# An audio tower with a mixture of experts: matrix work on 64x64 tiles, two loads held back, fills moved

## The edit

Block-diagonal 128x128 matmuls become matmuls on the four 64x64 quarters of the array: `up` (now without the split into high and low parts), the projections, and the centring of the three norms, which is now a product with the matrix I - 1/64. `down` takes the hidden activations as the stationary operand and gives token-major rows, so that the gates are broadcast scalars: `spread` and its copies go, and `gather` brings the sum back to feature-major order at the end. The residual enters through `residual_rows`. The two projections of the first low-rank steps (w and a) take their token mixing in pre-scaled weights. Copies and moves that served the old layout go. The weights derived from others are made in a shorter `late_weights` that no longer needs the expert weights. All first loads are on one queue; `rest` and the expert weights are issued later, behind semaphores. The zero matmuls ahead of the convolution go, and three of 256 columns stand behind group 0's key norms.

```diff
...
             sp.dma_start(first[:], weights["first"]).then_inc(first_loaded, 16)
+            sp.dma_start(Q[0].xT, x[0]).then_inc(x_loaded[0], 16)
+            sp.dma_start(Q[1].xT, x[1]).then_inc(x_loaded[1], 16)
             sp.dma_start(front[:], weights["front"]).then_inc(front_loaded, 16)
-            sp.dma_start(Q[1].xT, x[1]).then_inc(x_loaded[1], 16)
+            sp.wait_ge(S[0]["x1_ready"], nth(0, "x1_ready"))
             sp.dma_start(rest[:], weights["rest"]).then_inc(rest_loaded, 16)
-            sp.dma_start(w_up, weights["up"].rearrange("p (e h) -> p e h", e=EXPERTS)).then_inc(up_loaded, 16)
-            sp.dma_start(select_loaded[0:HALF], weights["select"].rearrange("p (e h) -> p e h", e=EXPERTS)).then_inc(up_loaded, 16)
-            sp.dma_start(b_down[0:HALF, :], weights["b_down"]).then_inc(up_loaded, 16)
+            sp.wait_ge(S[0]["kt_ready"], nth(0, "kt_ready"))
+            sp.dma_start(w_up[:], weights["up"].rearrange("p (e h) -> p e h", e=EXPERTS)).then_inc(up_loaded, 16)
+            sp.dma_start(b_down[0:2 * EXPERTS, :], weights["b_down"]).then_inc(up_loaded, 16)
             store(0)
...
             def late_weights(q):
                 if q == 0:
-                    pe.wait_ge(up_loaded, 48)
-                    mm(bank(0, 0)[:, 0:P], bd[:, W_A1, :], bd[:, W_A2, :], start=True, stop=True)
+                    pe.wait_ge(front_loaded, 16)
+                    pe.wait_ge(zeroed, 2)
+                    for k in range(3):
+                        for a in range(2):
+                            mm(bank(0, 0)[dup[a], k * D:(k + 1) * D], turned[dup[a], k * D:(k + 1) * D], (centre, centre, sq[:, W_A2, :])[k][dup[a]],
+                               start=True, stop=True)
                     for a in range(2):
                         last = mm(bank(0, 1)[dup[a], 0:1], w_g2[:], keep[:, 1:2], start=True, stop=True)
-                    for e in range(EXPERTS):
-                        last = mm(bank(0, 1)[:, P + e:P + e + 1], w_up[0:D, e, :], vec[0:D, BETA:BETA + 1], start=True, stop=True)
                     last.then_inc(late_built, 1)
...
+            def centred(q, k, src, w, start=True, stop=True):
+                for c in range(NCH):
+                    for a, b in CROSS:
+                        last = mm(bank(q, k + a)[dup[b], c * D:(c + 1) * D], src[dup[a], chunk_b(c, b)], w[dup[a]], start=start and c == 0, stop=stop,
+                                  skip_group_check=True)
+                return last
+            def centre_h(q):
                 if q == 0:
                     pe.wait_ge(front_loaded, 16)
                 pe.wait_ge(S[q]["h_ready"], nth(q, "h_ready"))
-                turn(q, 2, Q[q].hT, "h_turned")
+                centred(q, 2, Q[q].hT, centre_8).then_inc(S[q]["norm_cent"], 1)
...
+            def project_early(q):
                 if q == 0:
-                    pe.wait_ge(late_built, 3)
-                pe.wait_ge(S[q]["mixed"], MIXED["w"])
-                project(q, 0, bd[:, W_W1, :], Q[q].xm[:, M_W, :], "w1_proj")
-            def project_a(q):
-                pe.wait_ge(S[q]["mixed"], MIXED["a"])
-                if q == 0:
-                    pe.wait_ge(w_built, 7)
-                project(q, 1, w_a[:], Q[q].xm[:, M_A, :], "a_proj")
-            def project_k(q):
+                    pe.wait_ge(late_built, 7)
+                pe.wait_ge(S[q]["x1_ready"], nth(q, "x1_ready"))
+                for p, src in enumerate((Q[q].x1_now, Q[q].x1_last)):
+                    for k in (1, 0):
+                        for a in range(2):
+                            b = a if k else 1 - a
+                            last = mm(filled(bank(q, k)[dup[b], :]), w_pair[dup[a], k, p, :], src[dup[a]], start=p == 0, stop=p == 1,
+                                      skip_group_check=True)
+                        if p == 1:
+                            last.then_inc(S[q][("w1_proj", "a_proj")[k]], 1)
...
+            def project_late(q):
                 pe.wait_ge(S[q]["mixed"], MIXED["k"])
-                project(q, 3, bd[:, W_K, :], Q[q].xm[:, M_K, :], "k_proj")
-            def project_w2(q):
                 pe.wait_ge(S[q]["w1_act"], nth(q, "w1_act"))
-                project(q, 0, bd[:, W_W2, :], Q[q].low_w, "w2_proj")
+                for a in range(2):
+                    last = mm(filled(bank(q, 3)[dup[a], :]), sq[dup[a], W_K, :], filled(Q[q].xm[dup[a], M_K, :]), start=True, stop=True)
+                last.then_inc(S[q]["k_proj"], 1)
+                for a in range(2):
+                    last = mm(filled(bank(q, 0)[dup[1 - a], :]), sq[dup[a], W_W2, :], filled(Q[q].low_w[dup[a], :]), start=True, stop=True)
+                last.then_inc(S[q]["w2_proj"], 1)
...
+            def residual_rows(q):
+                pe.wait_ge(S[q]["ogb_ready"], nth(q, "ogb_ready"))
+                centred(q, 0, Q[q].hT, centre, True, False)
+                centred(q, 0, Q[q].ogb, w_vo[:, 1, :], False, False)
...
+            def turn_xn(q):
+                pe.wait_ge(S[q]["norm_done"], NORMS["ln2"])
+                turn(q, 1, Q[q].cent, "xn_turned")
...
+            def up(q, e):
+                if e == 0:
+                    pe.wait_ge(S[q]["xn_ready"], nth(q, "xn_ready"))
+                    if q == 0:
+                        pe.wait_ge(up_loaded, 32)
+                else:
+                    pe.wait_ge(S[q]["act_done"], nth(q, "act_done", 2 * e - 1))
+                    if e == 1:
+                        pe.wait_ge(S[q]["top"], 1)
+                for a, b in CROSS:
+                    k = UP_BANKS[(2 * e + a) % len(UP_BANKS)]
+                    last = mm(bank(q, k)[dup[b], :], w_up[dup[a], e, b * HALF:(b + 1) * HALF], Q[q].xnT[dup[a], :], start=True, stop=True)
+                last.then_inc(S[q]["up_done"], 1)
+            def down(q, e):
+                pe.wait_ge(S[q]["act_done"], nth(q, "act_done", 2 * e + 2))
+                if e == 0:
+                    pe.wait_ge(S[q]["gates_ready"], nth(q, "gates_ready"))
+                else:
+                    pe.wait_ge(S[q]["gated"], nth(q, "gated", e))
+                for c in range(NCH):
+                    for a in range(2):
+                        for b in range(2):
+                            last = mm(bank(q, DOWN_BANK)[dup[b], c * P + a * D:c * P + a * D + D], Q[q].hid[e % HID_SLOTS][a][:, chunk_b(c, b)],
+                                      w_down[:, e, :], start=True, stop=True)
+                last.then_inc(S[q]["down_done"], 1)
...
-                pe.wait_ge(S[q]["gates_split"], nth(q, "gates_split"))
-                mm(bank(q, 1), b_high[0:HALF, :], Q[q].gT_split, start=True, stop=False)
-                mm(bank(q, 1), b_low[0:HALF, :], Q[q].gT_split, start=False, stop=True).then_inc(S[q]["bias_done"], 1)
...
+                pe.wait_ge(S[q]["gates_ready"], nth(q, "gates_ready"))
+                for b in range(2):
+                    mm(bank(q, b)[:, 0:NCH * HALF].rearrange("p (c t) -> p c t", c=NCH), b_down[0:2 * EXPERTS, :],
+                       fm(Q[q].gates_fm[0:2 * EXPERTS, :])[:, :, b, :], start=True, stop=False, skip_group_check=True)
+                pe.wait_ge(S[q]["og_summed"], nth(q, "og_summed"))
+                for b in range(2):
+                    mm(bank(q, b)[:, 0:NCH * HALF].rearrange("p (c t) -> p c t", c=NCH), w_o[:], fm(Q[q].og_sum[:])[:, :, b, :],
+                       start=False, stop=False, skip_group_check=True)
+            def gather(q, k):
+                src = (Q[q].acc, Q[q].product[:, (EXPERTS - 1) % 2, :])[k]
+                if k == 0:
+                    pe.wait_ge(S[q]["added"], nth(q, "added"))
                 else:
+                    pe.wait_ge(S[q]["gated"], nth(q, "gated"))
+                for c in range(NCH):
+                    for a, b in CROSS:
+                        last = mm(bank(q, b)[dup[a], c * HALF:(c + 1) * HALF], src[dup[b], c * P + a * D:c * P + a * D + D], eye64[dup[b]],
+                                  start=False, stop=k == 1, skip_group_check=True)
+                if k == 1:
+                    last.then_inc(S[q]["gathered"], 1)
...
-                mm(bank(q, 3), select[0:HALF, e, :], Q[q].gT_split, start=True, stop=True).then_inc(S[q]["spread_done"], 1)
...
             pe.wait_ge(zeroed, 1)
-            keep_warm(0, "start", 0)
             pe.wait_ge(first_loaded, 16)
-            keep_warm(0, "loaded", 0)
-            pe.wait_ge(w_built, 5)
             conv(0, 2, range(0, 3))
             conv(0, 0, range(0, 2))
+            conv(0, 2, range(3, 5))
             conv(0, 0, range(2, 4))
-            conv(0, 2, range(3, 5))
             conv(0, 1, range(0, 2))
             conv(0, 1, range(2, 4))
+            conv(1, 2, range(0, 3))
             conv(1, 0, range(0, 2))
+            centre_h(0)
+            late_weights(0)
             conv(1, 0, range(2, 4))
-            turn_h(0)
-            conv(1, 2, range(0, 3))
             conv(1, 2, range(3, 5))
             conv(1, 1, range(0, 2))
```

(117 more changed lines are left out.)

645 lines of the change are left out of this document (250 added, 395 removed).

## What the kernel has to compute

```python
h = relu(einsum('blfd,fd,fdk->blk', windows(x), filt, W) + b_k)            # 64 x 248 x 64
xr, xw, xk, xv, xa, xg = [x + (shifted(x) - x) * x_mix[i] for i in range(6)]   # x = layernorm(h)
r, k, v = xr @ W_r, xk @ W_k, xv @ W_v
w = DECAY_SCALE * sigmoid(tanh(xw @ A_w) @ B_w + b_w)
a = sigmoid(xa @ A_a @ B_a + b_a);  g = sigmoid(xg @ A_g) @ B_g
# per step: S = S*exp(w) + (S @ -kk)(kk*a)^T + v k^T;  o = S r
o = groupnorm(o) * gn_w + gn_b + sum(r * k * r_k) * v
h = h + (o * g) @ W_o
xn = layernorm(h) * gamma + beta
w_full = softmax over the top 2 of (xn @ Wr + br), 0 for the other experts
y = sum over e of (gelu(xn @ W1[e] + b1[e]) @ W2[e] + b2[e]) * w_full[e]   # W1: 64 x 128, W2: 128 x 64
out = h + y
```

## The kernel as it stood

| quantity | value |
|---|---|
| median of 3 runs | 161.76 us (161.13 to 176.39) |
| the profiled execution: time | 159.98 us |
| its span on the slowest core (core 2) | 158.2 us |
| spans of the 8 cores | 156.3 to 158.2 us |
| TensorE (PE) busy | 140.2 us, 89% |
| VectorE (DVE) busy | 96.2 us, 61% |
| ScalarE (ACT) busy | 78.0 us, 49% |
| GpSimd (POOL) busy | 50.6 us, 32% |
| chain of waits: PE / DVE / ACT | 64% / 14% / 9% |

### One profiled run, no edit

One profiled execution on the slowest core, in us unless ns is written; L12 is line 12 of the kernel. 1 busy time (PEld: TensorE's weight loads), 2 busy tenths in 40 slices (PEclk: granted clock), 3 DMA queues, 4 the chain that ended last, 5 costly groups with the idle time before them and its releaser, 6 DMA issues.

```text
span 158.2 us, 4247 instructions; the slowest of 8 cores (156.3 to 158.2 us)
## 1 busy us (share of the span) xinstructions
PE 140.2 (89%) x1824; PEld 93.2 (59%) x1824; DVE 96.2 (61%) x187; ACT 78.0 (49%) x143; POOL 50.6 (32%) x70
## 2 busy tenths in 40 slices
PE   7779959899999899999968978969989999999990
PEld 5546538545765787888756867836454575433320
DVE  0240458989898979655363576486585587516353
ACT  3001344167561567432462331689738949774730
POOL 6123380504302582300004004002344900098651
PEclk9999997589999999999995599996999999999999
DMA  4998000000000000000000000000000000000011
GB/s 106 283 282 254 25 0 0 0 0 0 0 6 4 0 4 6 6 4 4 4 4 0 0 4 4 0 4 0 0 0 0 2 4 0 0 0 0 0 66 66
DMA packets 1330, 4.53 MB, mean 29 GB/s; under 512 B 160, under 2 KB 224, under 8 KB 1312
## 3 DMA queue, kind: packets, MB, share of 16 engines
q1 hardware_dynamic: 1168, 3.74, 8.1%
q10 hardware_dynamic: 144, 0.52, 1.1%
HBM read 3.74 MB, written 0.52 MB: 27 GB/s over the span
## 4 chain that ended last, share of the span: by engine, by line
PE 64%; DVE 14%; ACT 9%; DMA 4%; issue 4%; POOL 3%; POOLq 1%; DVEq 0%; ACTq 0%
PE psum L438 8%; PE psum L810 7%; PE psum L786 6%; PE psum L787 4%; PE psum L629 4%; DMA first<-in_first 4%; PE psum L482 4%; PE psum L798 3%; PE psum L498 3%; PE psum L646 3%; PE psum L586 2%; PE psum L468 2%; PE psum L751 2%; PE psum L695 2%; PE psum L736 2%
## 5 line engine op out<-in xcount | busy, mean ns | idle before, releaser
L354 POOL TENSOR_TENSOR st<-st,minus_half 128x8 f32<-128x8 f32 x6 | 10.3, 1716 | 49.4 <-DVE st L1325 49.4
L391 POOL TENSOR_TENSOR rT<-rT,early 128x512 f32<-128x512 f32 x14 | 19.2, 1377 | 20.2 <-DVE early L1554 18.2
L1157 ACT ACTIVATE early<-psum,rest 128x512 f32<-128x512 f32 x24 | 15.6, 686 | 6.6 <-PE psum L787 6.6
L786 PE MATMUL psum<-xn_split,up_high 128*128 128x512 f32 x32 | 15.2, 474 | 1.4 <-ACT early L1157 1.4
L787 PE MATMUL psum<-xn_split,up_low 128*128 128x512 f32 x32 | 13.3, 416 | 0.0
L810 PE MATMUL psum<-early,rest 128*64 128x512 f32 x48 | 12.3, 611 | 0.0
L786 PEld LDWEIGHTS psum<-xn_split,up_high 128*128 128x128 f32 x32 | 6.4, 199 | 7.1 <-ACT early L1157 4.2
L1554 DVE TENSOR_TENSOR early<-psum,kT 128x512 f32<-128x512 f32 x8 | 5.5, 691 | 7.7 <-PE psum L810 7.7
L498 PE MATMUL psum<-early,front 128*128 128x496 f32 x16 | 9.5, 707 | 0.4 <-ACT g_bias L1010 0.4
L1554 DVE TENSOR_TENSOR early<-psum,v_tm 128x512 f32<-128x512 f32 x8 | 5.5, 691 | 6.0 <-PE psum L810 3.6
L1449 DVE TENSOR_TENSOR gate_rows<-psum,rest 128x512 f32<-128x512 f32 x10 | 6.9, 689 | 3.0 <-PE psum L629 3.0
(11 more groups left out here) (224 smaller groups left out, 334.4 us busy)
## 6 DMA issues: line engine op xcount, KB each, us to landing
front<-in_front SPq DMA_DIRECT2D x1, 994.0 KB, 8.9
rest<-in_rest SPq DMA_DIRECT2D x1, 568.0 KB, 13.2
late<-in_x ACTq DMA_DIRECT2D x1, 512.0 KB, 6.3
late<-in_x SPq DMA_DIRECT2D x1, 512.0 KB, 11.9
staged_hats<-in_up SPq DMA_DIRECT2D x1, 512.0 KB, 12.1
out<-sq_y SPq DMA_DIRECT2D x2, 256.0 KB, 2.0
first<-in_first SPq DMA_DIRECT2D x1, 268.0 KB, 6.2
staged_hats<-in_select SPq DMA_DIRECT2D x1, 256.0 KB, 12.5
```

The costliest lines, as they stand in the source:

```text
L391: nc.gpsimd.tensor_tensor(t.h2T[:], t.h2T[:], t.product[:, e % 2, :], ALU.add).then_inc(S[q]["added"], 1)
L786: mm(bank(q, a), up_high[:, e, :], Q[q].xn_split[:, a, :], start=True, stop=False)
L1157: activation(Q[q].hid[e % HID_SLOTS][a], bank(q, a), ACT.Gelu, bias=b_up[:, e:e + 1]).then_inc(S[q]["act_done"], 1)
```

## A guess before measuring

The prediction took TensorE to bound the kernel from about 112 us to the end. It summed 161.8 - 15 - 5 - 4 + 2 to 139.8 us, rounded down to 138 for a lost GpSimd addition, range 130 to 147.

## Timing with the edit

Change in run time: -11.0%.

The changed kernel takes 143.68 us (median of 4 runs, 143.44 to 144.0) against 161.49 us before: a ratio of 0.8899 with a 95% interval of 0.8856 to 0.8941, or 17.8 us less. The span of the slowest core falls from 158.2 to 141.7 us.

What follows compares the result with a forecast made beforehand.

Steps and rivals of the forecast that it cites:

- TensorE limits the experts: From about 112 us to the end TensorE bounds the kernel, busy 39.48 of 40 us, so matmul time saved there shortens the run.
- `up` falls from 1.78 to 0.94 us per expert: In the expert stage, `up` on 64x64 quarters takes about 0.94 us instead of 1.78, saving some 13 us over 16 experts.
- `spread` goes with 7.4 us: In the expert stage, the `spread` matmuls, 7.4 us, go, and with them their copies on ScalarE.
- The additions cost 5 us, and `down` keeps its columns: In the experts, `gather`, residual and biases add about 5 us of matmuls, while `down` keeps its columns.
- 15 us net from the experts: Expert stage: 15 us net gain, most of it on the path, because ScalarE and VectorE lose work too.
- 5 us in front and 4 us behind it: Front: centring, bias columns, copies, mixes, load waits save 5 us; between there and the experts, paired projections perhaps 4 us.
- 2 us for new waits and a lower clock: Allowance of 2 us for `down`'s single PSUM bank, group 1's exposed norm chain and half-clock stretches where TensorE has less work.
- The rival, a clock at half through the experts: Thinner matmul stream halves the clock in the experts: 25 us of matmuls take 50, about 168 us; slower overall given 0.02.

## Looking back

### Why the prediction was right in its time and wrong in its largest term

The prediction was 138 us, between 130 and 147, faster with 0.95. The kernel took 143.68 us against 161.49: the direction and the range held, and the gain was 17.8 us where 23.5 were forecast.

**Main cause.** The time falls because TensorE gets through the experts with less to do and almost no wait, and because the work ahead of the first scores is shorter. From the last recurrent step to the last `down` the median core takes 43.0 us instead of 50.9, and the first scores start 7.05 us sooner; the other 2.55 us come between. In the experts the largest part is `spread`, the matmuls that laid out the gates, which are gone: 6.4 us of TensorE's time. What the experts gain hangs on one condition that the prediction did not see. Four quarter matmuls finish both halves of an `up` together, so the next one needs both banks back from gelu. The change gives `up` a third PSUM bank, which `spread` had held. With two banks alone the changed kernel took 158.20 us: 14.5 of the 17.8 us were gone, some 8 us of it by waits and the rest with the clock, which fell to half on most cores. The quarter form put alone into the kernel before made it some 10 us slower (170.61 us).

The Trainium skill's "TensorEngine Tiling (Array Packing)", "PSUM Bottleneck", says that tiling speeds up TensorE but not the evacuation of PSUM, which may become the next limit. The traces show the evacuation as the limit with two banks, where TensorE waits 8.6 us for gelu, against 1.3 with three, though `up` itself was hardly faster here (1.02 us instead of 1.13).

**TensorE limits the experts: right.** It is busy 43.49 of 45.10 us there after the change, and 48.40 of 50.40 before.

**`up` falls from 1.78 to 0.94 us per expert: wrong, and this is the step that failed.** 1.78 us was the sum of 15.2 and 13.3 us of busy time over 16 experts. The two lines alternate and their records overlap; by its starts an `up` took 1.13 us before. The new one takes 1.02 us. The term was 0.11 us per expert in these two, 1.8 us for all (2.2 us counted over all 16), where 13 were booked.

**`spread` goes with 7.4 us: nearly right in size.** By their starts the 16 took 6.4 us. With `spread` alone taken out of the kernel before, the stretch from the last recurrent step to the last `down` fell by 3.8 us and the time by about 1.8, which is within its noise; TensorE then waited 1.9 us for the norm of group 1 ahead of that group's router.

**The additions cost 5 us, and `down` keeps its columns: somewhat too low.** The biases, with the residual's output projection, took 4.1 us instead of 1.1, `gather` 2.1 us, and the residual's rows of group 1 1.0 us, about half of it saved again in the output projection. Each `down` took 0.07 us more, 1.2 us in all, where nothing was booked.

**15 us net from the experts: 7.9.** By starts, on a core at full clock there in both kernels, the stretch falls by 7.4 us: `spread` 6.4, `up` 3.2 (1.0 of it because the first `up` now stands ahead of the stretch), transposes and router 1.7, idle time 1.3, less 5.2 us of added or longer matmuls. Six of the eight cores of the kernel before lost some 0.6 us more to a half clock. `gather` stands behind the last `down`: the tail, where a GpSimd addition was to go, got 0.6 us longer. That the time still fell into the range is partly luck: 11 us too much in `up` met some 3 us that nobody had booked, and a range of 17 us.

**5 us in front and 4 us behind it: 7.05 and 2.55.** The sum of 9.6 us is close to 9, by two misses in opposite directions. The loads alone are worth 1.4 us (145.25 us with them put back). Loads and shorter derived weights together, put into the kernel before, brought the first scores 1.9 us sooner; leaving out the centring, together with `spread`, brought them 1.45 us sooner. If these two add up, some 3.7 us of the 7.05 are left to the other parts of the front, the paired projections, fewer mixes and copies, and to the clock, which were not tried apart. The clock cannot be all of it: from the start of the convolution to the first scores the kernel before took 35.3 us even on the core that was at half clock for only 3.4 us, and the kernel after takes 30.7 to 32.1 us.

**2 us for new waits and a lower clock: these did not come, but another cost did.** No wait on the single bank of `down` shows on TensorE, and from its first record, at 9.9 to 12.6 us, to the last matmuls the granted clock is 1.00 on all eight cores. The convolution, however, starts on an idle array: its first twelve records took 2.75 us, and 1.48 us with the zero matmuls put back ahead of it. The zero matmuls brought 0.8 us at the end, on the cores at full clock. The trace of the changed kernel has no record of the clock while these slow records run; the 1.00 that the profile prints there is no measurement. "TensorE: Matmul & The Clock Gate" of the Trainium skill, "What's actually happening", says that half rate is the idle default and activity lifts it. The two durations agree.

**The rival, a clock at half through the experts, did not happen**, but with two `up` banks the slowest core was granted 0.60 in two stretches of 8 us, and each core spent some 3 to 20 us of its experts at half clock: the rival was one PSUM bank away.

### What to carry to other kernels

Take the cost of interleaved matmuls from the distance of their starts, not from the sum of their records. Before tiling a matmul more finely, ask which buffers it then fills at the same time and who must empty them: the speed of the matmul was here worth little, and one more PSUM bank 14.5 us. A shorter stream on the limiting engine pays only where the next chain is shorter too.

### What the runs showed of the hardware

Four float32 matmuls of 512 columns on the four 64x64 quarters took 1.02 us, about as long as two pairs of fp32r matmuls of 128x128 (1.13 us). Four records of a 128x128 projection took 3.86 us at a granted clock of 0.50 and 1.66 us at 1.00. A convolution that started on an idle TensorE ran its first matmuls at about half the rate (2.75 against 1.48 us), in a stretch for which the trace has no record of the clock and the profile prints 1.00. With two `up` banks, the slowest core ran at a granted clock of 0.60 from 96 to 104 us, after a wait of 1.5 us for gelu that ended at 97.3 us.
